# Ternary FFN weights made by GpSimd over the last two attention bodies, and FFN's first two tiles among the last chunk's work

### What does this kernel compute?

```python
x = x + attention(layernorm(x), w_qkv, w_out)      # 4 batches x 16 heads, 1024 x 1024 scores each

def _quantize(w):                                  # w1, w2: 704 x 256; w3: 256 x 704
    gamma = jnp.mean(jnp.abs(w))
    return jnp.clip(jnp.round(w / (gamma + EPS)), -1.0, 1.0)

h = layernorm(x)
x1 = h @ _quantize(w1).T
x2 = h @ _quantize(w2).T
x = x + (sigmoid(x1) * x2) @ _quantize(w3).T
```

### What does the change do?

GpSimd makes the ternary weights instead of VectorE, each of the three weights in two halves and each half in three steps, one step in a slot behind that slot's subtraction: 11 steps in the last body but one and 7 in the last. The sums for the thresholds are sent out and read back, and the thresholds made, one body earlier; so the last body but one is now written out instead of being in the loop. A copy that stays with VectorE releases `w3_ready`. In the last chunk TensorE makes FFN's first hidden tile before the output unit of the chunk before, and the second before the last chunk's p v; the last chunk's output units come after the third hidden tile, and ScalarE's and VectorE's parts of them move with it.

```diff
-            with engine.Fori(TILES - AHEAD, BODIES - 1) as it:
+            with engine.Fori(TILES - AHEAD, BODIES - 2) as it:
                 body(it, norms=(False, True))
+            body(BODIES - 2, pre=True, norms=(False, True))
             body(BODIES - 1, last=True, norms=(False, True))
...
# SyncE, body
-                    if last and r == 0:
-                        sp.wait_ge(max_in[0], 16 * BODIES)
+                    if pre and r == 0:
+                        sp.wait_ge(max_in[0], 16 * (BODIES - 1))
                         sp.wait_ge(g_sum, 1)
                         values_out(sums, slice(G_SUM, G_SUM + 3), sum_out)
...
# GpSimd
+            def ternary(m):
+
+                i, half, part = m // 6, m // 3 % 2, m % 3
+                signs, w = ((w1q[:, :, 0:F], w1_raw), (w2q[:, :, :], w2_raw), (w3q[:, :, :], w3_raw))[i]
+                n = w.shape[1] // 2
+                z = slice(half * n, half * n + n)
+                below = neg16[:, 0:n * w.shape[2]].rearrange("p (a b) -> p a b", a=n)
+                if part == 0:
+                    if m == 0:
+                        gp.wait_ge(thr_set, 1)
+                    else:
+                        gp.wait_ge(ffn_w, m // 3)
+                    nc.gpsimd.tensor_scalar(below, w[:, z, :], col(NTHR + i), None, ALU.is_lt)
+                elif part == 1:
+                    nc.gpsimd.tensor_scalar(signs[:, z, :], w[:, z, :], col(THR + i), None, ALU.is_gt).then_inc(signs_set, 1)
+                else:
+                    gp.wait_ge(signs_set, m // 3 + 1)
+                    signs = signs[:, z, :]
+                    if i == 1:
+                        t = slice(FULL * P, F)
+                        nc.gpsimd.tensor_tensor(w1q[:, z, F:FT * P], signs[:, :, t], below[:, :, t], ALU.subtract)
+                        signs, below = signs[:, :, 0:FULL * P], below[:, :, 0:FULL * P]
+                    nc.gpsimd.tensor_tensor(signs, signs, below, ALU.subtract).then_inc(ffn_w, 1)
...
                         if not (last and r == BODY - 1):
                             low(i, 4 * g + 4 + i, 16 * g + 16)
+                        m = CT * r + i - 5 + (CT * BODY if last else 0)
+                        if (pre or last) and 0 <= m < 18:
+                            ternary(m)
...
# TensorE, body
+                    if last and r == BODY - 1:
+                        for part in (2, 3):
+                            pv_part(par, (r + 1) % 2, part, g - 1)
+                        pe.wait_ge(w3_ready, 1)
+                        pe.wait_ge(s_exp, 4 * CHUNKS - 1)
+                        hidden_tile(0, 0, 0, False)
+                        pe.wait_ge(tile_lo, it + 1)
+                        pe.wait_ge(o_lo, g)
+                        pe.wait_ge(wo_split, n + 1)
+                        out_unit(par, 0, bank_b(r))
+                        out_unit(par, 1, o_ps[(r + 1) % 2])
+                        pe.wait_ge(s_exp, 4 * CHUNKS)
+                        hidden_tile(0, 0, 1, False)
+                        pe.wait_ge(acc_b, g - 1)
+                        for part in range(PV_PARTS):
+                            pv_part(par, r % 2, part, g)
+                        continue
...
             bodies(pe, body)
-            pv_part(1, 1, 2, CHUNKS - 1)
-            pe.wait_ge(ffn_w, 2)
-            pe.wait_ge(s_exp, 4 * CHUNKS)
-            hidden_tile(0, 0, 0, False)
-            pv_part(1, 1, 3, CHUNKS - 1)
-            hidden_tile(0, 0, 1, False)
+            hidden_tile(0, 0, 2, True)
             pe.wait_ge(acc_b, CHUNKS - 1)
             pe.wait_ge(o_lo, CHUNKS)
             pe.wait_ge(wo_split, HEADS)
...
# ScalarE
             bodies(act, body)
-            o_high(1, CHUNKS - 1)
-            act.wait_ge(p_lo, 4 * CHUNKS)
+            act.wait_ge(p_lo, 4 * CHUNKS - 2)
+            act.wait_ge(w3_ready, 1)
...
+                        if first and s == 0 and f == 1:
+                            o_high(1, CHUNKS - 1)
...
# VectorE
-                        if last and at == 4:
+                        if pre and at == 4:
                             thresholds()
-                        if last and at >= 5 and at % 2 == 1:
-                            ternary((at - 5) // 4, (at - 5) // 2 % 2)
+                        if last and at == 12:
+                            dve.wait_ge(ffn_w, 6)
+                            nc.vector.tensor_copy(w3q[0:TAIL, FULL, :], w3q[TAIL:P, FULL, :]).then_inc(w3_ready, 1)
 
             bodies(dve, body)
 
             add_out(B - 1, 2, 0, u_ps[0], CHUNKS - 2)
             add_out(B - 1, 2, 1, o_ps[0], CHUNKS - 2)
-            o_low(1, CHUNKS - 1)
-            add_out(B - 1, 3, 0, u_ps[1], CHUNKS - 1)
-            add_out(B - 1, 3, 1, o_ps[1], CHUNKS - 1)
-            dve.wait_ge(acc_b, CHUNKS)
+            dve.wait_ge(w3_ready, 1)
+            dve.wait_ge(acc_b, CHUNKS - 1)
...
+                        if first and s == 0 and f == 2:
+                            add_out(B - 1, 3, 0, u_ps[1], CHUNKS - 1)
+                            add_out(B - 1, 3, 1, o_ps[1], CHUNKS - 1)
+                            dve.wait_ge(acc_b, CHUNKS)
...
+                        if first and s == 0 and f == 1:
+                            o_low(1, CHUNKS - 1)
```

More of the change, by code:

```diff
@@ L163, in layer @@
         thr_set, signs_set = sem("thr_set"), sem("signs_set")
-        ffn_w = sem("ffn_w")
+        ffn_w, w3_ready = sem("ffn_w"), sem("w3_ready")
         dve_step = sem("dve_step")
@@ L324, in ffn_weights, with body @@
                 sp.dma_start(w3_raw[TAIL:P, FULL, :], w3t[FULL * P:F, :]).then_inc(w3_in, 16)
-            def body(it, norms, first=False, last=False):
+            def body(it, norms, first=False, pre=False, last=False):
                 for r in range(BODY):
@@ L360, in body @@
                             sp.wait_ge(w_max, n + 3)
+                            if pre and r == 2:
+                                sp.wait_ge(sum_in, 16)
                             values_out(rows_of(z, 2), both(W_MAX, z), max_out[z])
@@ L365, in body @@
                             values_in(rows_of(z, 2), 2, max_in[z])
-                        if i == 0 and last and r == 0:
+                        if i == 0 and pre and r == 0:
                             sp.wait_ge(sum_out, 16)
@@ L529, in _, with hidden_tile, body @@
                 first_unit(u)
-            def body(it, norms, first=False, last=False):
+            def hidden_tile(j, s, f, again):
+                i = 2 * FT * j + s * FT + f
+                products = ((w1q, 0, x1_done, hid_done if f in (1, FULL) else sig_done), (w2q, 1, x2_done, hid_done))
+                for wq, half, done, read in products[:1] if f == FULL else products:
+                    if again:
+                        pe.wait_ge(read, i - 1)
+                    n = 0
+                    for k in range(KD):
+                        for a in (HI, LO):
+                            last = nc.tensor.matmul(s_ps[f % 2][:, half * CH:(half + 1) * CH],
+                                                    wq[:, k, f * P:(f + 1) * P],
+                                                    xnT[:, a, k, bass.ds((2 * j + s) * CH, CH)],
+                                                    start=n == 0, stop=n == 2 * KD - 1)
+                            n += 1
+                    last.then_inc(done, 1)
+            def body(it, norms, first=False, pre=False, last=False):
                 for r in range(BODY):
@@ L648, in ffn @@
                             pe.wait_ge(xt_lo, len(first_banks) + LN_GROUPS)
-                        if not first or s > 0 or f >= 2:
+                        if not first or s > 0 or f >= 3:
                             hidden_tile(j, s, f, True)
                 if first:
-                    pe.wait_ge(ffn_w, 3)
                     pe.wait_ge(acc_b, CHUNKS)
@@ L818, in ffn @@
                                 act.wait_ge(y_done, 4 * j + 2 * s - 2)
-                            if first and s == 1 and f == 1:
-                                act.wait_ge(ffn_w, 3)
                             act.wait_ge(hid_done, i)
@@ L995, in thresholds @@
                                         ALU.mult).then_inc(thr_set, 1)
[L997 to L1020, removed]
             def kq_low(dst, par, c, bank):
@@ L1248, in ffn @@
                         if f > 0:
-                            if first and s == 0 and f == FT:
-                                dve.wait_ge(ffn_w, 3)
                             dve.wait_ge(hid_hi, i)
```

### What does the profiler show before the change?

One profiled execution on the slowest core, in us unless ns is written; L12 is line 12 of the kernel. 1 busy time (PEld: TensorE's weight loads), 2 busy tenths in 40 slices (PEclk: granted clock), 3 DMA queues, 4 the chain that ended last, 5 costly groups with the idle time before them and its releaser, 6 DMA issues.

```text
span 2206.9 us, 46722 instructions
## 1 busy us (share of the span) xinstructions
PE 2139.3 (97%) x13120; PEld 1155.8 (52%) x13120; DVE 1821.7 (83%) x4045; ACT 1595.9 (72%) x2293; POOL 1105.4 (50%) x527
## 2 busy tenths in 40 slices
PE   4899999999999999999999999999999999999799
PEld 2455555555555555555555555555555555555365
DVE  5688888888888888988888889888888888888876
ACT  2677777777777777777777777777777777777444
POOL 2655555555555555555555555555555555555200
PEclk9999999999999999999999999999999999999999
DMA  5898887887887778777877777878877878787411
GB/s 122 174 156 159 154 158 149 156 158 157 154 151 152 156 147 157 154 157 148 155 152 154 149 155 155 158 146 156 157 156 151 157 156 159 149 156 154 79 39 38
DMA packets 1172040, 322.89 MB, mean 146 GB/s; under 512 B 1095264, under 2 KB 1171360, under 8 KB 1172000
## 3 DMA queue, kind: packets, MB, share of 16 engines
q1 hardware_dynamic: 1172000, 322.40, 75.3%
HBM read 49.55 MB, written 4.26 MB: 24 GB/s over the span
## 4 chain that ended last, share of the span: by engine, by line
PE 80%; DVE 13%; issue 4%; DMA 1%; SPq 1%; POOL 1%; ACT 0%; DVEq 0%; ACTq 0%; POOLq 0%
PE s_ps L473 25%; PE o_ps L489 25%; PE u_ps L451 13%; PE u_ps L463 7%; DVE mx L1048 5%; PE u_ps L501 3%; PE o_ps L501 3%; PE s_ps L622 3%; DVE acc L1073 1%; PE o_ps L666 1%; PE u_ps L666 1%; DVE cst L928 1%; DVE v L1029 1%; DVE qT L1024 1%; PE u_ps L606 1%
## 5 line engine op out<-in xcount | busy, mean ns | idle before, releaser
L407 POOL TENSOR_TENSOR p_hl<-prob,p_hl 128x1024 f16<-128x1024 f32 x512 | 1091.2, 2131 | 939.8 <-ACT p_hl L713 921.8
L704 ACT ACTIVATE prob<-s_ps,nbias,cst 128x1024 f32<-128x1024 f32 x512 | 616.9, 1205 | 455.1 <-DVE nbias L1050 454.9
L1048 DVE TENSOR_REDUCE mx<-s_ps 128x1 f32<-128x1024 f32 x512 | 625.7, 1222 | 257.7 <-PE s_ps L473 250.4
L473 PE MATMUL s_ps<-kT,qT 128*128 128x512 f16 x3072 | 748.7, 380 | 9.0 <-ACT prob L704 8.9
L489 PE MATMUL o_ps<-pT,v 128*128 128x512 f16 x3072 | 748.8, 380 | 8.4 <-DMA pT<-p_hl 8.4
L713 ACT CAST p_hl<-prob 128x1024 f16<-128x1024 f32 x512 | 535.4, 1046 | 44.1
L489 PEld LDWEIGHTS o_ps<-pT,v 128*128 128x128 f16 x3072 | 300.9, 98 | 373.5 <-issue 14.1
L473 PEld LDWEIGHTS s_ps<-kT,qT 128*128 128x128 f16 x3072 | 295.5, 98 | 316.5 <-ACT prob L704 7.5
L451 PE MATMUL u_ps<-xnT,w_hl 128*128 (+1 forms) x1518 | 370.2, 380 | 7.2 <-DVE kT L1024 4.5
L451 PEld LDWEIGHTS u_ps<-xnT,w_hl 128*128 128x128 f16 x1518 | 147.2, 98 | 189.2 <-issue 7.8
L463 PEld LDWEIGHTS u_ps<-w_hl,xnT 128*128 (+1 forms) x3048 | 180.8, 98 | 30.0
(11 more groups left out here) (106 smaller groups left out, 1568.8 us busy)
## 6 DMA issues: line engine op xcount, KB each, us to landing
w_raw<-w_qkv SPq DMA_DIRECT2D x132, 192.0 KB, 2.7
pT<-p_hl SPq DMA_TRANSPOSE x1024, 3.1
wo_raw<-w_out SPq DMA_DIRECT2D x64, 128.0 KB, 2.7
stage<-rows SPq DMA_DIRECT2D x64, 128.0 KB, 3.6
out<-acc SPq DMA_DIRECT2D x8, 512.0 KB, 2.9
acc<-x SPq DMA_DIRECT2D x1, 2944.0 KB, 13.8
acc<-x SPq DMA_DIRECT2D x1, 1152.0 KB, 8.9
rows<-cst SPq DMA_DIRECT2D x64, 1.0 KB, 3.2
```

The source lines that it names most:

```text
L407: nc.gpsimd.tensor_tensor(p_hl[:, i, LO, :], prob[:, i, :], p_hl[:, i, HI, :], ALU.subtract).then_inc(p_lo, 1)
L473: last = nc.tensor.matmul(s_ps[i % 2][:, half * CH:(half + 1) * CH], qT[:, par, a, c * CH + i * P:c * CH + (i + 1) * P], kT[:, par, b, hal ...
L704: nc.scalar.activation(prob[:, i, :], s_ps[i % 2][:, :], ACT.Exp, bias=nbias[:, c:c + 1], scale=col(EXP_SC + head_par), accum_out=rsum[:, ...
L1048: nc.vector.reduce_max(mx[:, c:c + 1], s_ps[i % 2][:, :], X).then_inc(s_max, 1)
```

### What were the times without the change?

| | |
|---|---|
| time, median of 3 | 2209.7 us (2208.91 to 2209.74) |
| the profiled execution | 2208.71 us, its span 2206.9 us |
| TensorE busy | 2139.3 us (97%) |
| VectorE busy | 1821.7 us (83%) |
| ScalarE busy | 1595.9 us (72%) |
| GpSimd busy | 1105.4 us (50%) |
| chain that ended last | TensorE 80%, VectorE 13%, issue 4%, DMA 1% |
| granted clock of TensorE, whole span | 0.997 |

### What was predicted before the run?

TensorE sets the pace in steady bodies; in the last, VectorE's ternary work makes it wait. Waits of 11.75 us, 3 for slower matmuls and 2 of latency, less 3, leave about 14 off 2209.7: 2196 us, range 2191 to 2204.

### Did it help?

The kernel needs nearly the same time, 0.47% less.

| | before | after |
|---|---|---|
| time, median of 5 | 2208.91 us (2206.75 to 2209.74) | 2198.0 us (2197.24 to 2199.56) |
| ratio | | 0.9953, 95% interval 0.994 to 0.9965 |
| span of the profiled execution | 2206.9 us | 2196.2 us |
| VectorE busy | 1821.7 us | 1815.4 us |
| GpSimd busy | 1105.4 us | 1139.6 us |

The kernel is 10.9 us faster, and the spans differ by 10.7 us. Nearly all of that is there by the first round of the FFN: its third hidden tile, which started at 2086.78 us, starts at 2076.26 us. From there the two traces run in parallel.

A forecast was written before the change was run, and what follows sets the result against it.

The forecast's parts named there:

- three waits of TensorE: Last body: TensorE waits 4.62 us for an exponential, 2.13 ahead of an output unit, 5.00 for the last chunk's transposes; 11.75 together.
- slower matmuls: Last chunk: work partly at the lower clock, twelve matmuls in 4.12 us where six take 1.46; perhaps 3 us to gain.
- hidden latency: Around the last transposes: two hidden tiles there, and the last output behind the third tile, hide about 2 us more.
- took back, 3 us: Deduction of 3 us: last body's short chunks near ScalarE's and transposes' needs; VectorE still paces FFN's first hidden tiles.
- GpSimd's step would take 1.47 us: Score slots: with about 1.75 us idle in each and a 128x768 product at 1.47 us, a step should fit with little backlog.
- comparison of 2.74 us: Last body: one of VectorE's comparisons for the ternary weights, with the score maxima queued behind VectorE's weight work.
- VectorE's relief: Last two bodies: ternary weights leave VectorE for GpSimd; thresholds, about 1.2 us of VectorE, move a body earlier, where it has slack.
- The way to the other side: GpSimd comparisons of 4 us make 18 slots over 6 us, delaying transposes about 36 us: near 2232 us; slower by over 0.2%: 0.07.

### Why was the prediction right, and which steps were not?

The time forecast was 2196 us, within 2191 to 2204; measured were 2198.0 us. The gain was forecast as about 14 us and was 10.9; the kernel before came out 0.8 us lower in the comparison than in the runs that the forecast started from, which brought the time nearer to the forecast by luck.

**The main cause.** TensorE's idle time around the last chunk is filled and shortened, and it takes both parts of the change. With TensorE's new order alone the kernel took 0.9984 of the time before, 3.6 us less; with the weights moved to GpSimd alone 0.9992, 2.6 us less by the medians and within the uncertainty of nothing; together 0.9953, 10.9 us. Without the new order an earlier last score only moves the wait for its transposes forward, which still was 4.71 us and was followed by twelve matmuls in 4.82 us. With the weights left to VectorE in the last body, TensorE still waited 4.62 us for an exponential; with them moved and the order of before, 1.60 us. That it was GpSimd that took them is not what helped: with the same 18 small steps over two bodies made by VectorE, the time was 0.9937 of before.

**The sum of the waits.** The prediction took three waits of TensorE, 11.75 us, and about 3 us of slower matmuls as what can go. Of the three, 1.82 us stayed, and 3.1 us of new ones came (0.80, 0.58, 1.31 and 0.41 us), so the net is 6.8 us. The slower matmuls were sized about rightly: before, single groups lay 0.55, 1.18 and 1.37 us above what their like took at full clock (2.01 and 2.64 against 1.46 us, 4.12 against 2.75), 3.1 us in all. Together that is 9.9 us of the 10.9; what the prediction added for hidden latency, 2 us, and took back, 3 us, no run measured by itself. The granted clock from 2060 to 2080 us was 0.91 before and is 1.00 after, so after the change TensorE stays at its higher level, 2.4 GHz.

**The step that failed: GpSimd's step would take 1.47 us, fit a slot's 1.75 us of idle time, and leave little backlog.** The price was read from a two-input product. The comparisons took 2.04 to 2.75 us. GpSimd ran without a pause from 1992.51 to 2055.92 us, its subtractions began up to 3.3 us after the copies they read were done, and so the transposes were late. With the steps cut to a few columns and the other weights left at zero the kernel took 2195.11 us beside 2199.24 us: the steps cost 4.1 us, where the prediction had none for them, by the backlog and by the waits of VectorE told next, which the run does not divide.

**A cost that was not thought of: VectorE waits while GpSimd works.** With GpSimd's steps spread over three bodies instead of two, which gave GpSimd idle time again, the time was 0.9957 of before, no better than the change. There an operation on five elements took 2.09 us on VectorE and ended 0.02 us after a GpSimd subtraction. The Trainium skill, "SBUF — State Buffer", section "Who interferes with whom", says that a `tensor_scalar` in one of VectorE's two-port modes and a GpSimd operation exclude each other for a whole instruction, the first to issue going first. The traces agree: the five-element operation took 0.23 us with GpSimd idle, and one on two elements 1.57 us with a GpSimd operation running and 0.16 us without. Which mode they ran in, no row shows. The kernel before paid this too: in its last body the same two took 1.91 and 2.11 us, and the comparison of 2.74 us (2.81 in VectorE's timeline), which the prediction gave as the price of VectorE's ternary work, began while a GpSimd subtraction ran, while one of the same size took 0.94 us elsewhere. So a part of what the prediction called VectorE's work was waiting for GpSimd.

**The step that failed in the split.** The prediction gave nearly all the gain to VectorE's relief and about 2 us to hidden latency by the new order. Moved alone, the weights brought 2.8 us in the trace, and the order alone 4.4 us. The wait of 5.00 us for the last transposes was mostly not VectorE's lateness, since with the weights moved alone 4.71 us of it stayed. In the chain of before it is the way of the last tile through its exponential, its copy, its subtraction and its transposes; here it went when other work was put into it.

**The way to the other side.** The prediction's case for a slower kernel supposed comparisons of 4 us and a delay of about 36 us. They took about half of that, and no subtraction began more than 3.3 us after its copy.

**What the allowance hid.** The 3 us that the prediction took back were put down to short chunks near ScalarE's and the transposes' limits, and to VectorE's pace in the FFN. The kernel with GpSimd's steps cut to a few columns is 14.9 us faster than the one before, a little over the forecast 14 with that allowance in it. So the steps' 4.1 us are about what the sum lacked. That the allowance itself was of the right size is not shown.

**What stays open.** The same 18 steps on VectorE instead of GpSimd took 0.9937 of the time before (0.992 to 0.9954). This interval overlaps that of the change (0.994 to 0.9965), and the two were not run side by side; that VectorE carries the steps about as well is shown, that it is faster is not. How much of VectorE's lateness before was its own work and how much was waiting for GpSimd, no run divides.

### What carries over to other kernels?

Price an operation that moves to another engine by a row of that engine with the same kind of operation: here a comparison took 2.04 us and more where the nearest row, a product of more elements, had 1.47. An engine's idle time is only usable if its load does not hold up others: look for tiny operations of one engine that take two microseconds and end together with an operation of another. Before moving work to another engine, try it in small steps spread over more time where it is: here that brought about as much. And a wait at the end of a long chain of engines is hardly shortened by making its start earlier (here 4.71 us instead of 5.00); put other work into it, and count the two as one gain.

### What did the runs show of the hardware?

GpSimd's comparison with one input of 704 elements in each partition (2.05 us) took longer than its subtraction of two half-precision inputs of the same length (1.52 us); VectorE did the same steps in 0.58 and 0.51 us on average. The Trainium skill, "GPSIMD Engine Reference", section 4.1 "Engine selection", calls GpSimd about twice as slow as VectorE for two inputs and roughly at line rate for one. Here it was 3.0 times as slow with two inputs and 3.6 times with one; the measurement decides.

A VectorE operation on five elements in each partition took 0.23 us, and 2.09 us when a GpSimd operation had begun just before it; it ended 0.02 us after that one.
